# A graph network's attention layers: combining inside the aggregation's block, with h fetched back early and the bias added in the projection

## The diff under test

The combining moves into the block of `aggregate_rows`, and the division by the degree too (`mean_dve`). The sync engine loads h back as soon as the places of the ring that no later chunk uses are free. GpSimd no longer takes part in the combining; its 15 tiles go to VectorE. All is done in five parts of five tiles. The bias is added to h in the projection, where ScalarE now evicts the turned tile and VectorE takes the product. elu leaves out its -1, which the next projection subtracts from the turned tile.

```diff
 # project
+                    if bias is not None:
+                        sp.dma_start(bias_b[:, :], row_broadcast(bias)).then_inc(loaded, 16)
...
-                        if t < NT and not after:
-                            dve.wait_ge(turned, t + 1)
-
-                            if t >= 2:
-                                dve.wait_ge(product, t - 1)
-                            dve.tensor_copy(f_t[:, t % 2, :], ps_t[t % 2][:, 0:F]).then_inc(f_ready, 1)
+                        if t < NT and bias is not None:
+                            dve.wait_ge(product, t + 1)
+                            bank = ps_h[t % 2]
+                            dve.tensor_tensor(h_sb[:, t, :], bank[:, 0:F], bias_b[:, :], ALU.add).then_inc(taken, 1)
+                            dve.tensor_copy(alphas[:, t, 0:2 * nh], bank[:, F:F + 2 * nh]).then_inc(taken, 1)
...
-                    lead = 0 if f_of is not None else RT - 1
+                    lead = RT - 1
...
-                        if after and 1 <= t <= NT:
+                        if 1 <= t <= NT:
...
-                            act.activation(f_t[:, u % 2, :], ps_t[u % 2][:, 0:F], ACT.Copy).then_inc(f_ready, 1)
-                        if t >= lead:
+                            if less:
+                                act.activation(f_t[:, u % 2, :], ps_t[u % 2][:, 0:F], ACT.Identity, bias=offset[:, 0:1]).then_inc(f_ready, 1)
+                            else:
+                                act.activation(f_t[:, u % 2, :], ps_t[u % 2][:, 0:F], ACT.Copy).then_inc(f_ready, 1)
+                        if t >= lead and bias is None:
 # aggregate_rows
+                PARTS = ((0, 5), (5, 10), (10, 15), (15, 20), (20, NT))
+                SHARE = 15
+                flat = ring[:, :, :].rearrange("p s w -> p (s w)")
+                H0 = C % SLOTS
+                h_sb = flat[:, H0 * W:H0 * W + NT * F].rearrange("p (t f) -> p t f", f=F)
+                work = flat[:, 0:NT * F].rearrange("p (t f) -> p t f", f=F)
+                H_LAST = C - SLOTS + -(-NT * F // W) - 1
...
+                def combine_act(act):
...
+                    def own(t0, t1):
+                        for t in range(t0, t1):
+                            for h in range(nh):
+                                cols = slice(h * ch, (h + 1) * ch)
+                                last = act.activation(work[:, t, cols], h_sb[:, t, cols], ACT.Copy, scale=small[:, 1, t, h:h + 1])
+                        last.then_inc(own_made, 1)
+
+                    def raise_part(n):
+                        t0, t1 = PARTS[n]
+                        act.wait_ge(cut_made, n + 1)
+                        act.activation(h_sb[:, t0:t1, :], h_sb[:, t0:t1, :], ACT.Exp).then_inc(raised, 1)
+
+                    if nh == 1:
+                        for t0, t1 in PARTS:
+                            own(t0, t1)
+                        return
+                    own(SHARE, 20)
+                    if finish == "elu":
+                        raise_part(0)
+                    own(20, NT)
+                    if finish == "elu":
+                        for n in range(1, len(PARTS)):
+                            raise_part(n)
+
+                def combine_dve(dve):
...
+                    dve.wait_ge(back, 16)
...
+                    def part(n):
+
+                        t0, t1 = PARTS[n]
+                        if nh == 1:
+                            dve.wait_ge(own_made, n + 1)
+                            for t in range(t0, t1):
+                                v.step(dve.scalar_tensor_tensor(work[:, t, :], acc[:, t, 0:F], edge_max[:, t, 0:1], work[:, t, :], ALU.mult, ALU.add))
+                            dve.wait_ge(sv, v.n)
+                            return
+                        v.step(dve.tensor_tensor(by_head(acc, t0, t1), by_head(acc, t0, t1), spread(edge_max, t0, t1), ALU.mult))
+                        if t1 <= SHARE:
+                            v.step(dve.tensor_tensor(by_head(work, t0, t1), by_head(h_sb, t0, t1), spread(self_max, t0, t1), ALU.mult))
+                        else:
+                            dve.wait_ge(own_made, n - 2)
+                        dve.wait_ge(sv, v.n)
+                        v.link(dve.tensor_tensor(work[:, t0:t1, :], work[:, t0:t1, :], acc[:, t0:t1, 0:F], ALU.add))
+
+                    def cut_part(n):
+                        t0, t1 = PARTS[n]
+                        dve.tensor_scalar(h_sb[:, t0:t1, :], work[:, t0:t1, :], 0.0, None, ALU.min).then_inc(cut_made, 1)
+
+                    def elu_part(n):
+
+                        t0, t1 = PARTS[n]
+                        dve.wait_ge(raised, n + 1)
+                        v.step(dve.scalar_tensor_tensor(h_sb[:, t0:t1, :], work[:, t0:t1, :], 0.0, h_sb[:, t0:t1, :], ALU.max, ALU.add))
...
+                    for n in range(len(PARTS)):
+                        part(n)
+                        if finish == "elu":
+                            cut_part(n)
+                            if n:
+                                elu_part(n - 1)
+                        elif finish == "add":
+                            add_part(n)
+                        else:
+                            relu_part(n)
...
                 @block.sync
...
+                    if nh:
+                        used = loaded(mybir.EngineType.SP, used_d, H_LAST, 1, 1, CX)
+                        sp.wait_ge(product, used[0] & 511)
+                        sp.nop(nofuse=True)
+                        sp.dma_start(h_sb, table.rearrange("(t p) f -> p t f", p=P)).then_inc(back, 16)
```

More of the change, by code:

```diff
@@ L1132, in _, with project @@
                                 sum_up(j)
-        def project(h_sb, f_of, weights, attention, nh, put, n_puts, table, table_src, after=None):
+        def project(h_sb, f_of, weights, attention, nh, put, n_puts, table, table_src, after=None, bias=None, less=0.0):
             cols = len(weights) * F + 2 * nh
@@ L1140, in project @@
                 RT = 4
+                all_loaded = 16 * (len(weights) + len(attention) + (bias is not None))
                 vec = sb(st, "vec", [P, 2, F], fp32)
+                bias_b = sb(st, "bias_b", [P, F], fp32)
+                offset = sb(st, "offset", [P, 1], fp32)
+                offset_set = sem(st, "offset_set")
                 prod = sb(st, "prod", [P, 2, F], fp32)
@@ L1198, in _ @@
                     turn(0)
-                    pe.wait_ge(loaded, 16 * (len(weights) + len(attention)))
+                    pe.wait_ge(loaded, all_loaded)
                     pe.wait_ge(columns_made, 1)
@@ L1214, in _ @@
                     v = Chain(dve, sv)
+                    if less:
+                        dve.memset(offset[:, :], -less).then_inc(offset_set, 1)
                     if f_of is None:
@@ L1218, in _ @@
                     if attention:
-                        dve.wait_ge(loaded, 16 * (len(weights) + len(attention)))
+                        dve.wait_ge(loaded, all_loaded)
                         for k in range(K2):
@@ L1249, in _ @@
                         act.wait_ge(scale_made, 1)
-                    lead = 0 if f_of is not None else RT - 1
+                    lead = RT - 1
+                    if less:
+                        act.wait_ge(offset_set, 1)
                     for t in range(NT + lead):
@@ L1620, in _, with aggregate_rows @@
                     act.activation(edge_aux[:, :, 0:nh], at_src[:, :, 0:nh], ACT.Exp).then_inc(exped, 1)
-        def aggregate_rows(acc, table, ring, nh=0, aux=None, begun=0):
+        def aggregate_rows(acc, table, ring, nh=0, aux=None, begun=0, finish="mean"):
             n_aux = 2 * nh + 1
@@ L1638, in aggregate_rows @@
                 zeroed = sem(st, "zeroed")
+                small = sb(st, "small", [P, 6, NT, max(nh, 1)], fp32)
+                back = sem(st, "back")
+                ready = sem(st, "ready")
+                exped = sem(st, "exped")
+                scales_made = sem(st, "scales_made")
+                own_made = sem(st, "own_made")
+                cut_made = sem(st, "cut_made")
+                raised = sem(st, "raised")
+                x_made = sem(st, "x_made")
+                stored = sem(st, "stored")
+                sv = sem(st, "dve_chain")
+                PARTS = ((0, 5), (5, 10), (10, 15), (15, 20), (20, NT))
[4 more added lines that the diff above has]
+                work = flat[:, 0:NT * F].rearrange("p (t f) -> p t f", f=F)
+                assert NT * F <= H0 * W and H0 + -(-NT * F // W) <= SLOTS
+                H_LAST = C - SLOTS + -(-NT * F // W) - 1
                 def landed(c):
@@ L1648, in loaded @@
                     return values
+                def combine_act(act):
+                    act.wait_ge(ready, 1)
+                    act.activation(small[:, 0:2, :, :], small[:, 0:2, :, :], ACT.Exp).then_inc(exped, 1)
+                    act.wait_ge(scales_made, 1)
+                    act.wait_ge(back, 16)
+                    ch = F // nh
+                    def own(t0, t1):
```

(143 more changed lines are left out.)

## What the kernel has to compute

```python
h = jnp.maximum(_layernorm(x, axis=-1), 0.0)
x = x + L1(h)      # two attention layers with elu between them
h = jnp.maximum(_layernorm(x, axis=-1), 0.0)
x = x + L2(h)      # h @ W_self + mean over edges of the 32 largest of h @ W_neigh
h = jnp.maximum(_layernorm(x, axis=-1), 0.0)
x = x + L3(h)      # one attention layer, then relu

# an attention layer (self loops are among the edges)
h = (x @ W).reshape(n, heads, -1)
e = leaky_relu(al_s[src] + al_d[dst], 0.2)
ex = jnp.exp(e - segment_max(e, dst)[dst])
alpha = ex / (segment_sum(ex, dst)[dst] + 1e-16)
out = segment_sum(h[src] * alpha[:, :, None], dst) + b
```

## The kernel as it stood

| what | value |
|---|---|
| median of 3 runs | 3480.17 us (3480.12 to 3480.36) |
| profiled execution, its own time | 3479.33 us |
| its span | 3478.1 us |
| VectorE (DVE) busy | 2358.3 us, 68% |
| TensorE (PE) busy | 2187.0 us, 63% |
| GpSimd (POOL) busy | 2057.0 us, 59% |
| ScalarE (ACT) busy | 1463.1 us, 42% |
| mean granted TensorE clock | 0.795 of full speed |

### Its profile

The page is one execution under the profiler, slowest core; times in us unless marked ns, Lnnn a source line. Parts: engine busy times, 40 slices in busy tenths (PEclk is TensorE's granted clock), DMA queues, the critical chain, the costliest instruction groups (busy, mean ns, idle before and its releaser), DMA issues. The chain is left out here.

```text
span 3478.1 us, 58598 instructions
## 1 busy us (share of the span) xinstructions
PE 2187.0 (63%) x11420; PEld 1320.9 (38%) x11420; DVE 2358.3 (68%) x6455; ACT 1463.1 (42%) x5195; POOL 2057.0 (59%) x2213
## 2 busy tenths in 40 slices
PE   3555877867755777727366661577867566377772
PEld 2233545633643333316244330233433256233331
DVE  5863977868798776565577556955555569777655
ACT  2233434411417998823444441300000042499983
POOL 2567777730535777706677772267777534477772
PEclk9665999988877998755699885756587788699875
DMA  2054988974622333317233332033333345133333
GB/s 54 0 159 155 302 266 264 296 221 116 201 87 67 106 106 105 103 61 254 69 106 105 106 105 68 31 102 105 106 105 106 85 146 149 38 106 105 106 106 103
DMA packets 285057, 433.03 MB, mean 125 GB/s; under 512 B 56485, under 2 KB 221284, under 8 KB 284772
## 3 DMA queue, kind: packets, MB, share of 16 engines
q0 software_dynamic: 95232, 261.03, 24.6%
q1 hardware_dynamic: 161768, 146.25, 14.5%
q10 hardware_dynamic: 27772, 22.75, 2.1%
HBM read 345.00 MB, written 84.83 MB: 124 GB/s over the span
## 5 line engine op out<-in xcount | busy, mean ns | idle before, releaser
L1297 POOL DMA_INDIRECT ring<-table,gidx_d x1568 | 1487.9, 949 | 852.9 <-issue 360.7
L1727 PE MATMUL ps<-ring,hot 128*128 x3328 | 1238.0, 494 | 565.2 <-ACT ring L1675 204.1
L1713 DVE TENSOR_TENSOR acc<-acc,ps 128x265 f32 (+2 forms) x1664 | 707.8, 425 | 581.5 <-PE ps L1727 475.2
L1727 PEld LDWEIGHTS ps<-ring,hot 128*128 128x128 f32 x3328 | 652.4, 227 | 1150.5 <-issue 1096.3
L1675 ACT ACTIVATE ring<-ring,edge_aux 128x64 f32<-128x64 f32 (+1 forms) x3528 | 959.3, 355 | 271.2 <-DMA ring<-table,gidx_d 264.0
L872 POOL DMA_INDIRECT sent<-rows,rank_i x416 | 419.0, 1007 | 140.7 <-issue 91.4
L1114 PE MATMUL ps_a<-back,hot_a 128*128 128x256 f32 x1024 | 319.6, 414 | 112.6 <-DVE hot_a L1032 112.5
L1694 DVE TENSOR_SCALAR hot<-iota,local_d 128x128 f32<-128x128 f32 x1664 | 377.7, 305 | 15.2 <-issue 15.1
L1248 ACT ACTIVATE dev<-var 128x25 f32<-128x25 f32 x3 | 0.7, 225 | 700.8 <-DVE var L154 700.8
L1107 PE MATMUL ps_e<-parts,hot_e 128*128 x1176 | 223.0, 311 | 61.4 <-ACT rows L865 41.2
L1043 DVE TENSOR_TENSOR x_sb<-x_sb,ps_a 128x256 f32 x512 | 215.1, 420 | 48.1 <-PE ps_a L1114 36.9
(11 more groups left out here) (300 smaller groups left out, 1694.8 us busy)
## 6 DMA issues: line engine op xcount, KB each, us to landing
back<-sent SPq DMA_DIRECT2D x512, 130.0 KB
ring<-table,gidx_d POOLq DMA_INDIRECT x1568, 2.8
hot_s<-one_hots SPq DMA_DIRECT2D x147, 128.0 KB, 3.6
hot_d<-one_hots ACTq DMA_DIRECT2D x147, 128.0 KB, 3.3
low<-low_rows SPq DMA_DIRECT2D x98, 128.0 KB, 5.0
one_hots<-hot SPq DMA_DIRECT2D x98, 128.0 KB
sent<-rows,rank_i POOLq DMA_INDIRECT x416
table<-h_sb SPq DMA_DIRECT2D x10, 640.0 KB, 3.3
```

The source lines that it names most:

```text
L1297: pool.indirect_dma_start(out=ring[:, c % SLOTS, 0:F], out_offset=None, in_=table, in_offset=bass.IndirectOffsetOnAxis(ap=gidx_d[:, c:c + ...
L1713: dve.tensor_tensor(acc[:, bass.ds(t, 1), 0:W], acc[:, bass.ds(t, 1), 0:W], ps[n % B][:, 0:W].unsqueeze(1), ALU.add).then_inc(added, 1)
L1727: nc.tensor.matmul(ps[n % B][:, 0:W], hot[:, b % 2, n % STEP_C, :], ring[:, bass.ds(slots[n % B], 1), 0:W].rearrange("p o w -> p (o w)"), ...
```

## Forecast, written ahead of the run

The prediction took DVE, working alone or waiting behind the three attention aggregations and the last mean, to bound those stretches. Savings of 16.4 + 25 + 10.4 + 12.3 + 7.7 + 1.5 = 73.3 us gave 3407 us, range 3396 to 3422.

## Timing with the edit

The edit saved 2.1% of the run time.

The kernel after took 3404.98 us (median of 4 runs, 3402.99 to 3409.32), the kernel before 3480.14 us beside it (4 runs, 3476.59 to 3480.36). The ratio is 0.9786, with a 95% interval of 0.9774 to 0.9798: 2.1% faster, 75 us.

A forecast was written before the change was run, and what follows sets the result against it.

The forecast's parts named there:

- Block changes: Behind the aggregations: DVE idles before its first combining operation; merging removes four block changes, about 4.1 us each, 16.4 us.
- The wait before the large multiply: In three combinations DVE waits 25.4 us for the bias queued behind h; moving it and fetching h early saves 25.
- The passes: Shorter DVE work in the combinations: 10.4 us in elu, 12.3 in the second layer, 7.7 in the last.
- 25 fused operations: Second layer's combining afterwards: 0.475 us each, plus 7 of adds and 2.5 of start and gaps, 21.4 us, saving 12.3.
- The projections: ACT and DVE swap work, worth 2 us in all, less about half a microsecond for the bias load: 1.5 us saved.
- The load of the bias: Extra load in the middle projection, expected to cost about half a microsecond.
- The way to a slower end: Early fetch of h slows 48 last gathers in three layers from 1.25 to 2 us: 3500 us; chance of slower 0.02.

## Afterwards

### Why the prediction was right

Forecast were 3407 us, within 3396 to 3422; measured were 3404.98. The main cause of the outcome is that VectorE's chain alone set the length of the stages behind each aggregation, so that everything taken out of it there came off the end: the four stages from the last sum of an aggregation on lost 76.1 us of a span that lost 74.3.

**Block changes, forecast 16.4 us.** Right. With the combining put back into a block of its own and nothing else changed, VectorE stood idle 3.6 to 4.8 us at each of the four block ends, 16.6 us in all, and 14.6 of the 75 us gained were lost.

**The wait before the large multiply, forecast 25 us.** Right, and for the reason given, the bias in the queue behind 3200 KB of h. With only the bias moved ahead of h the kernel before became 23.6 us faster. Moving the bias into the projection would not have been enough, for the kernel after needs h itself at its first operations: with the fetch of h put behind the last product, 11.9 us passed from its issue to the first use, the waits grew by 20.9 us and the time by 20.7. So the early fetch that the prediction names beside the bias is needed too.

**The passes, forecast 30.4 us (10.4, 12.3 and 7.7).** The mechanism was right: fewer and shorter passes of VectorE over the 25 tiles. GpSimd's multiply and VectorE's exclude each other: with GpSimd out of the kernel before, the multiply fell from 13.29 to 6.83 us and the kernel by 8.0 us, although VectorE took over GpSimd's work. The addition of the bias is the largest piece: with it back in the combining, 15 passes of 1.49 us returned, and the stages grew by 23.4 us. The second layer was sized too small: 25 fused operations were put at 0.475 us each, the mean in the table of groups, but one starts 0.40 us after the last, before that one's record ends, as the same row showed by its 10.0 us of busy time for all 25. After the change each set of five took 2.07 us:

```profile
2091.30 2.07 DVE L1751 SCALAR_TENSOR_TENSOR ring<-acc,small,ring 128x256 f32<-128x256 f32 x5 [2.32 <-ACT ring L1692]
```

So that stage lost 27.8 us where 25 to 26 had been worked out.

**The end of the kernel, no term.** The store behind the last pass took 9.7 us in the kernel before and 7.3 in the one after, and 9.7 and 7.2 to 7.3 in all other kernels with the old and the new combining. These 2.4 us are part of the 20.9 that the last stage lost and stood nowhere in the forecast's sum. The output now leaves in five parts of five tiles instead of four of five to seven; whether that is why was not tested.

**The projections, forecast a gain of 1.5 us.** This term failed: no gain came. That ACT and DVE swap work was valued at 2 us without any working, but neither sets the pace there. In the traces of before and after the three projections became 2.4 us longer, of which most is chance: three kernels with the old projection took 178.0 to 178.7 us for them, three with the new one 177.8 to 181.0, which is 0.9 us more in the mean. Busy time of each engine in two stretches of the last projection, first before, then after (us, PE, PEld, DVE, ACT, POOL, clock, DMA):

```profile
2799.00:2811.00 12.00, 12.00 (x67) 10.06 (x66) 4.45 (x12) 10.07 (x33) 0.00 (x0) 1.00 0.32 109
2811.00:2823.00 12.00, 12.00 (x66) 10.07 (x65) 4.58 (x11) 9.12 (x32) 0.00 (x0) 1.00 0.32 111
```

```profile
2744.00:2756.00 12.00, 12.00 (x64) 10.03 (x64) 5.00 (x21) 9.30 (x22) 0.00 (x0) 0.98 0.29 102
2756.00:2768.00 12.00, 12.00 (x66) 10.11 (x65) 5.47 (x22) 8.85 (x21) 0.00 (x0) 1.00 0.34 119
```

TensorE is busy for 12.00 of 12 us either way, at a granted clock of 0.98 to 1.00 (the upper level, 2.4 GHz), and VectorE for less than half. That is why the addition of the bias costs almost nothing here, and also why the swap brings nothing. The load of the bias, put at half a microsecond in the middle projection, costs about 1 us: from the end of elu to the first product passed 10.4 to 10.8 us with it, and 9.5 to 9.9 in the kernels without it.

**The way to a slower end, the early fetch slowing the gathers to 2 us each for the whole last stretch.** It delays them only while it lands: ScalarE waited up to 4.16 us for a chunk just behind the fetch. GpSimd kept issuing a gather every 1.25 us, and the delay is given back before the aggregation ends, because ScalarE takes 1.06 us for a chunk (0.51 in the second layer). The three aggregations took 1224.3 us against 1224.0. The price of this way did not add up either: 0.75 us more for 48 gathers in three layers is 108 us, which on top of 3407 makes 3515 and not 3500; the kernel would have been slower by either figure.

For the stages 71.8 us had been forecast and 76.1 came, mostly by the store at the end (2.4) and the fused operations (1.6). For the projections 1.5 us of gain had been forecast and 2.4 of loss came. The two misses, about 4 us each, nearly cancel; that the time came out within 2 us is partly luck.

### What to carry to other kernels

Look for stretches where one engine works alone between two busy stages: there a block's end (about 4 us here), a small load queued behind a large one, and each pass count in full, while the same pass is nearly free in a stage that another engine keeps busy. Before giving work to GpSimd beside VectorE, see in the profile whether VectorE's operation grows by the length of GpSimd's; if it does, nothing is gained (here taking GpSimd's share away made the kernel 8.0 us faster). Before building an early fetch, try the order of the queue: one moved line gave 23.6 us here.

### What the runs showed of the hardware

An addition or multiply of two SBUF tensors on VectorE and a multiply on GpSimd do not run side by side. In the kernel before both started at 1496.53: GpSimd kept its 6.62 us, and VectorE took 13.29 us for what it did in 6.83 us with GpSimd out of the combining. With VectorE's pass begun first (the bias moved ahead of h), it was GpSimd that took 10.46 us, longer by 3.84 for an overlap of 3.97, while VectorE's pass kept its 6.82. The wait shows as a longer operation, not as idle time, so the columns of idle time hide it. The Trainium skill states this in "SBUF — State Buffer", section "SBUF: two separate sides": a VectorE operation with two SBUF inputs and a GpSimd operation that reads SBUF share a pair of ports, and whichever starts first keeps it for its whole instruction while the other is blocked. The traces agree, whichever of the two was held up.

A group's mean duration on VectorE can be longer than the distance between starts, since records overlap: five-tile passes show 1.49 us and start 1.40 us apart where the next one does not wait for the result, and 1.52 us apart where it does.
